# Shared expert of a gated attention and mixture-of-experts layer: gate and up products with held weights and 512 moving rows, in three parts

### Which function is being tuned?

```python
# x here: the 2048 normalized rows, 256 columns; M = 176, SH = 2
scores = jax.nn.sigmoid(x @ w_router)
... # choose 6 of 32 experts per row: combine[row, expert]
eo = jnp.einsum('etm,emh->eth', jax.nn.silu(x gate_w) * (x up_w), down_w)
routed = jnp.einsum('te,eth->th', combine, eo)
shared = jax.nn.silu(x @ sh_gate_w) * (x @ sh_up_w) @ sh_down_w   # 256 -> 352 -> 256
out = residual + jnp.tanh(g_ffn[0]) * (routed + shared)
```

### What does the change do?

The gate and up products are turned round. For all four batches of a group at once, 128 columns of the gate weight (and then of the up weight) are held, and the 512 transposed rows of the four batches move past them. The 352 hidden columns are covered in three parts, at 0, 128 and 224 (the last overlaps the second by 32). The result arrives with hidden columns on partitions, which is the form that the down product needs, so the three transposes of each batch and their copy are gone. Silu and the multiplication take three steps of 128x512 in place of four of 128x352. Down products alternate between two banks, 4 and 7. In the last group the multiplications of parts 1 and 2 stand inside the making of the tile table, the additions to the rows behind it, and a wait for the scores stands ahead of the ranks.

```diff
--- before.py
+++ after.py
@@ -57,9 +57,8 @@
 KNOWN_AT = TMP_AT + 1024
 X2T_AT = TMP_AT + TMP_SIZE
 SILU_AT = X2T_AT + GB * L
-HS_AT = SILU_AT + SHM
-HST_AT = HS_AT + SHM
-SHOUT_AT = HST_AT + 4 * P
+HST_AT = SILU_AT
+SHOUT_AT = HST_AT + SHP * GB * P
 ROUTER_AT = SHOUT_AT + L
 assert ROUTER_AT + KC * E <= ARENA
 
@@ -191,7 +190,7 @@
         scattered = [sem(f"scattered{i}") for i in range(AHEAD)]
         payload_free = sem("payload_free")
         gate_ready, silu_ready, sh_h_ready = sem("gate_ready"), sem("silu_ready"), sem("sh_h_ready")
-        sh_hT_ready, sh_hT_copied = sem("sh_hT_ready"), sem("sh_hT_copied")
+        up_ready = sem("up_ready")
         sh_ready, sh_copied = sem("sh_ready"), sem("sh_copied")
         sh_stored = [sem(f"sh_stored{b}") for b in range(GB)]
         sh_added = sem("sh_added")
@@ -261,6 +260,16 @@
 
             return (work, r * P + at) if r < 2 else (arena, CONV_AT + (r - 2) * P + at)
 
+        GATE_BANK, UP_BANK, DOWN_BANK = (5, 7, 5), 6, (4, 7)
+
+        def sh_hT(c, b=0, n=GB):
+
+            return win(arena, HST_AT + (c * GB + b) * P, [[1, n * P]])
+
+        def sh_out(b):
+
+            return bank[DOWN_BANK[b % 2]][:, 0:L]
+
         def context(g, s, i, n):
 
             return win(arena, CTX_AT + g * BLK * HD * GB + s * HALF * DH * GB + i,
@@ -424,7 +433,7 @@
                             pool.wait_ge(scattered[sent % AHEAD], sent // AHEAD * 16)
                         nth_of = b * TOPK + k
                         if g == NG - 1 and 0 < nth_of < GB * TOPK // 2:
-                            pool.wait_ge(sh_h_ready, g * GB + 1 + nth_of // 3)
+                            pool.wait_ge(sh_h_ready, g * SHP + 1 + nth_of // 4)
                         elif g == NG - 1 and nth_of:
                             pool.wait_ge(t_xT, 1 + (nth_of - GB * TOPK // 2) // 2)
                         nc.gpsimd.indirect_dma_start(
@@ -496,19 +505,15 @@
                         nc.scalar.copy(win(arena, CONV_AT + h * BLK * NP * GB, [[1, BLK * NP * GB]]),
                                        bank[2 + h % 2][:, 0:BLK * NP * GB]).then_inc(conv_copied, 1)
 
-                def silu(b):
-                    act.wait_ge(gate_ready, g * GB + b + 1)
-                    nc.scalar.activation(win(arena, SILU_AT, [[1, SHM]]), bank[5][:, 0:SHM], ACT.Silu).then_inc(silu_ready, 1)
-
-                def copy_sh_hT(g, b):
-                    act.wait_ge(sh_hT_ready, g * GB + b + 1)
-                    nc.scalar.copy(win(arena, HST_AT, [[1, SHP * P]]), bank[7][:, 0:SHP * P]).then_inc(sh_hT_copied, 1)
+                def silu(c):
+                    act.wait_ge(gate_ready, g * SHP + c + 1)
+                    nc.scalar.activation(sh_hT(c), bank[GATE_BANK[c]][:, :], ACT.Silu).then_inc(silu_ready, 1)
 
                 def copy_shared(g, b):
                     if g:
                         act.wait_ge(sh_stored[b], 16 * g)
                     act.wait_ge(sh_ready, g * GB + b + 1)
-                    nc.scalar.copy(win(*shout_at(b), [[1, L]]), bank[4][:, 0:L]).then_inc(sh_copied, 1)
+                    nc.scalar.copy(win(*shout_at(b), [[1, L]]), sh_out(b)).then_inc(sh_copied, 1)
 
                 if attend:
 
@@ -533,8 +538,6 @@
                                 win(bank[5 + p], b * L, [[P, BLK], [DH, NH], [1, DH]]))
                         last.then_inc(q_ready, 1)
                     empty_conv(range(HALF))
-                if route and g:
-                    copy_sh_hT(g - 1, GB - 1)
                 if attend and route:
                     empty_conv(range(HALF, HALF + 2))
                 if route and g:
@@ -563,12 +566,10 @@
                 if attend:
                     empty_conv(range(HALF + 4 if route else HALF, NH))
                 if route:
-                    for b in range(GB):
-                        if b < GB - 1 or not attend:
-                            copy_sh_hT(g, b)
-                        if b + 1 < GB:
-                            silu(b + 1)
-                        if b < GB - 1 and attend:
+                    for c in range(1, SHP):
+                        silu(c)
+                    if attend:
+                        for b in range(GB - 1):
                             copy_shared(g, b)
 
             group(-1, True, False)
@@ -720,19 +721,17 @@
                     sum_to_parts(s, 1).then_inc(pairs_summed, 1)
                     dve.wait_ge(pairs_summed, (g + 1) * 2 + s + 1)
 
-                def shared_times(b):
-
-                    dve.wait_ge(silu_ready, g * GB + b + 1)
-                    if b:
-                        dve.wait_ge(sh_hT_ready, g * GB + b)
-                    nc.vector.tensor_tensor(win(arena, HS_AT, [[1, SHM]]), win(arena, SILU_AT, [[1, SHM]]),
-                                            bank[6][:, 0:SHM], ALU.mult).then_inc(sh_h_ready, 1)
+                def shared_times(c):
+
+                    dve.wait_ge(silu_ready, g * SHP + c + 1)
+                    dve.wait_ge(up_ready, g * SHP + c + 1)
+                    nc.vector.tensor_tensor(sh_hT(c), sh_hT(c), bank[UP_BANK][:, :], ALU.mult).then_inc(sh_h_ready, 1)
 
                 def add_shared(b):
 
                     dve.wait_ge(sh_ready, g * GB + b + 1)
                     r = rows[:, g * GB + b, :]
-                    nc.vector.scalar_tensor_tensor(r, bank[4][:, 0:L], gates[:, 1:2], r, ALU.mult,
+                    nc.vector.scalar_tensor_tensor(r, sh_out(b), gates[:, 1:2], r, ALU.mult,
                                                    ALU.add).then_inc(sh_added, 1)
 
                 def choose():
@@ -844,20 +843,10 @@
                     if not attend:
                         spread_known()
                     place_rows(*chosen)
-                    if not attend:
-                        shared_times(1)
                 if route and not attend:
-                    add_shared(0)
-
-                    def meanwhile():
-                        shared_times(2)
-                        add_shared(1)
-
-                    describe_tiles(meanwhile)
+                    describe_tiles(lambda c: shared_times(c))
                     spread_tables()
-                    for b in range(2, GB):
-                        if b == 3:
-                            shared_times(3)
+                    for b in range(GB):
                         add_shared(b)
                 if attend:
                     times_q(1, (lambda: shared_times(1)) if route else None)
@@ -865,8 +854,6 @@
                         shared_times(2)
                     sum_to_parts(1, 0)
                     sum_rest(1)
-                    if route:
-                        shared_times(3)
                 return count[0]
 
             def describe_known(link):
@@ -963,7 +950,7 @@
                 chain(nc.vector.tensor_scalar(flat(full, E), flat(nt, E), 0.0, None, ALU.is_gt))
                 chain(nc.vector.tensor_scalar(flat(past, E), flat(run[src] + PAD, E), lane[:, 0:1], None, ALU.is_le))
                 chain(nc.vector.tensor_tensor(flat(pn, E), flat(past, E), flat(nt, E), ALU.mult))
-                between()
+                between(1)
                 nc.vector.tensor_reduce(flat(ex), flat(past, E), AX, ALU.add)
                 chain(nc.vector.tensor_reduce(flat(first), flat(pn, E), AX, ALU.add))
 
@@ -975,6 +962,7 @@
                 nc.vector.tensor_reduce(flat(a_e), flat(skip, E), AX, ALU.add)
                 chain(nc.vector.tensor_reduce(flat(n_e), flat(pn, E), AX, ALU.add))
                 chain(nc.vector.tensor_tensor(flat(first), flat(first), flat(a_e), ALU.subtract))
+                between(2)
                 off, top, start, meta = tmp(1), tmp(1), tmp(1), tmp(3)
                 chain(nc.vector.tensor_scalar(flat(off), lane[:, :], flat(first), float(P), ALU.subtract, ALU.mult))
                 chain(nc.vector.tensor_scalar(flat(top), flat(n_e), -float(P), 0.0, ALU.add, ALU.max))
@@ -1115,46 +1103,38 @@
                                                            source(2 * p + b, k), ident[:, :])
                         last.then_inc(ready, 1)
 
-                def shared_up(b):
-                    if b:
-                        pe.wait_ge(sh_h_ready, g * GB + b)
-                    for half in range(2):
+                def shared_up(c):
+
+                    for half, to in ((0, GATE_BANK[c]), (1, UP_BANK)):
+                        if c and half:
+                            pe.wait_ge(sh_h_ready, g * SHP + c)
                         for k in range(KC):
-                            last = nc.tensor.matmul(bank[5 + half][:, 0:SHM], x2T(b, k),
-                                                    shgu_sb[:, k, half * SHM:(half + 1) * SHM],
+                            at = half * SHM + SHP_AT[c]
+                            last = nc.tensor.matmul(bank[to][:, :], shgu_sb[:, k, at:at + P],
+                                                    win(arena, X2T_AT + k * P, [[KC * P, GB], [1, P]]),
```

(46 more changed lines are left out.)

### What does the profiler show before the change?

How to read it: one execution, slowest core, us unless ns; L and a number is a source line. 1 busy time by engine, 2 the same in 40 slices (tenths; PEclk the granted TensorE clock), 3 DMA queues, 4 the chain that set the end, 5 groups by cost and what they waited for, 6 DMA issues and landing times.

```text
span 512.8 us, 8791 instructions
## 1 busy us (share of the span) xinstructions
PE 435.5 (85%) x2162; PEld 330.4 (64%) x2162; DVE 303.5 (59%) x1162; ACT 201.7 (39%) x522; POOL 275.5 (54%) x226
## 2 busy tenths in 40 slices
PE   0936989999999687799999999999999999999600
PEld 0726768768767565477777777777777777777400
DVE  4999898998986665334444444444444444444156
ACT  4531734644642511134444444444444444444300
POOL 2000027748758737558766666666566666666700
PEclk9986999999999698789999999999999999999955
DMA  6999913323369876858767666667666666666599
GB/s 257 383 354 396 384 40 130 130 75 107 120 214 366 299 262 201 256 195 133 127 118 127 113 114 116 118 114 125 114 112 115 116 123 119 116 115 103 67 331 334
DMA packets 59462, 91.56 MB, mean 179 GB/s; under 512 B 6797, under 2 KB 50189, under 8 KB 59149
## 3 DMA queue, kind: packets, MB, share of 16 engines
q1 hardware_dynamic: 35759, 55.07, 31.9%
q0 software_dynamic: 20160, 29.11, 31.6%
q10 hardware_dynamic: 3486, 6.73, 3.9%
HBM read 47.87 MB, written 43.02 MB: 177 GB/s over the span
## 4 chain that ended last, share of the span: by engine, by line
PE 69%; DVE 16%; DMA 7%; ACT 4%; issue 3%; DVEq 0%; SPq 0%; POOL 0%; POOLq 0%; ACTq 0%
PE bank L1261 24%; PE bank L1280 18%; PE bank L1250 5%; PE bank L1271 4%; DVE arena L702 4%; PE bank L1123 4%; PE bank L1103 3%; PE bank L1144 3%; PE bank L1091 3%; DMA arena<-token_sums 2%; DMA token_sums<-shd_sb,dest 2%; DMA payload<-expert_lists 2%; PE bank L1092 1%; ACT payload L548 1%; DVE arena L659 1%
## 5 line engine op out<-in xcount | busy, mean ns | idle before, releaser
L430 POOL DMA_INDIRECT expert_lists<-payload,slots x96 | 103.5, 1078 | 116.2 <-DVE slots L809 77.8
L1261 PE MATMUL bank<-wgu,work 128*128 x432 | 148.1, 466 | 1.3 <-DVE work L1018 1.3
L1280 PE MATMUL bank<-wd,work 88*128 x432 | 111.9, 382 | 0.0
L1036 DVE TENSOR_TENSOR work<-work,bank 128x176 f32<-128x176 f32 x108 | 36.5, 338 | 121.8 <-ACT work L593 121.8
L1261 PEld LDWEIGHTS bank<-wgu,work 128*128 128x128 f32 x432 | 74.8, 193 | 25.4 <-issue 2.9
L593 ACT ACTIVATE work<-bank 128x176 f32<-128x176 f32 x108 | 34.2, 317 | 111.4 <-PE bank L1261 111.4
L1280 PEld LDWEIGHTS bank<-wd,work 88*128 88x128 f32 x432 | 73.9, 191 | 6.2 <-issue 0.2
L445 POOL DMA_INDIRECT token_sums<-shgu_sb,dest x35 | 54.5, 1558 | 29.8 <-ACT shgu_sb L608 25.5
L1018 DVE COPY work<-bank 128x256 f32<-128x256 f32 x108 | 45.8, 424 | 28.9 <-PE bank L1250 28.9
L445 POOL DMA_INDIRECT token_sums<-q_sb,dest x28 | 43.6, 1558 | 23.6 <-ACT q_sb L608 15.9
L702 DVE TENSOR_TENSOR arena<-arena,q_sb 128x448 f32<-128x448 f32 (+7 forms) x120 | 45.4, 456 | 1.7 <-ACT arena L496 1.6
(11 more groups left out here) (174 smaller groups left out, 569.5 us busy)
## 6 DMA issues: line engine op xcount, KB each, us to landing
payload<-expert_lists SPq DMA_DIRECT2D x108, 152.0 KB, 2.6
wgu<-w_gu SPq DMA_DIRECT2D x9, 704.0 KB
expert_lists<-blank SPq DMA_DIRECT2D x1, 5016.0 KB, 23.4
wgu<-w_gu SPq DMA_DIRECT2D x1, 4928.0 KB, 18.9
arena<-token_sums SPq DMA_DIRECT2D x9, 512.0 KB, 8.8
wd<-w_down SPq DMA_DIRECT2D x4, 704.0 KB
token_sums<-blank SPq DMA_DIRECT2D x1, 2304.0 KB, 26.6
token_sums<-blank SPq DMA_DIRECT2D x1, 2176.0 KB, 23.0
```

Of the source, the lines that this page charges most:

```text
L430: nc.gpsimd.indirect_dma_start(lists, bass.IndirectOffsetOnAxis(ap=slots[:, g % 2, b, k:k + 1], axis=0), pay[g % 2][:, b, :], None).then_i ...
L1036: nc.vector.tensor_tensor(win(work, H_AT + t % 2 * M, [[1, M]]), win(work, SG_AT + t % 2 * M, [[1, M]]), bank[2 + t % 2][:, M:2 * M], ALU. ...
L1261: last = nc.tensor.matmul(bank[2 + t % 2][:, 0:2 * M], xT_half(t, k), wgu[:, bass.ds(e * WGU_E + k * 2 * M, 2 * M)], start=(k == 0), stop= ...
L1280: last = nc.tensor.matmul(bank[6 + t % 2][:, 0:L], hT_half(t, c), wd[:, bass.ds(e * WD_E + c * L, L)], start=(c == 0), stop=(c == 1))
```

### How long did it take before?

| what | value |
|---|---|
| median of 3 runs | 513.12 us (513.07 to 515.66) |
| profiled execution, its own time | 514.59 us |
| span of the profile | 512.8 us |
| TensorE busy | 435.5 us (85%) |
| VectorE busy | 303.5 us (59%) |
| ScalarE busy | 201.7 us (39%) |
| GpSimd busy | 275.5 us (54%) |
| chain that ended last | TensorE 69%, VectorE 16%, DMA 7%, ScalarE 4% |
| 83 to 122 us (a group) | TensorE busy 36.70, VectorE 34.55, ScalarE 20.52; granted clock 1.00 |
| 161 to 183 us (head of the last group) | TensorE busy 16.15, VectorE 13.38; granted clock 0.77 |
| 200 to 208 us | TensorE busy 4.70; granted clock 0.61 |
| 230 to 300 us (tiles) | TensorE busy 70.00 of 70.00; granted clock 1.00 |

### What was expected?

TensorE was taken to bound the group ends and the tiles, VectorE's loop to hold up the last group's table. 3.5 us over three groups and about 5 us in the last: 513.1 - 8.5 = 504.5 us, range 500.5 to 509.5.

### Faster or slower?

About level: a run takes 0.49% less time than it did.

The changed kernel takes 512.65 us in the median (507.69 to 515.89, 20 runs), the kernel before 514.13 us (512.2 to 516.02, 20 runs). The ratio of the two is 0.9951 with a 95% interval from 0.993 to 0.9972, or 2.5 us less. Ratios here are of fast runs, without those over 1.5% above a kernel's fastest one: these are five of the changed kernel's twenty and none of the kernel before, and the medians of all runs are only 1.5 us apart (0.9971). The forecast was 504.5 us, a gain of 8.5 us.

A forecast was written before the change was run, and what follows sets the result against it.

The forecast's parts named there:

- The small steps: End of each group, set by TensorE: gate and up 0.85 us more, four sets of transposes 1.7 us less, down products unchanged.
- a new wait for the third multiplication: End of each group: TensorE waits for VectorE's third multiplication instead of the fourth; counted within 1.0 to 1.4 us gain per group.
- The three groups: Groups ahead of the last: gain of 1.0 to 1.4 us per group, 3.5 us over three.
- The last group: Tile table starts some 3.5 us earlier, and work behind it takes about 3.5 us instead of 5.5; about 5 us gained.
- one addition less: Last group's tile table: it keeps its length but for one addition fewer.
- The step that failed: Tiles behind the last group: bound by TensorE at an unchanged pace, so the earlier start moves the end by 8.5 us.
- The forecast's case on the other side: Slow first part delays ranks and table; earlier tile loads meet weight transfers and scatters longer: about 516 us, slower 0.03.
- The slow first part: Head of the last group: the first part's 512 columns at low clock could delay ranks and table; slower 0.03.

### Why was the prediction wrong?

**The small steps held.** The forecast let TensorE set the pace at the end of each group and counted 0.85 us more for gate and up, 1.7 us less for the transposes that go, and a new wait for the third multiplication. Gate and up of one group measured 0.82 us more (11.03 us of busy time instead of 10.21), and the new wait is there, with 0.72 us. The three groups were to give 3.5 us. TensorE's attention that stands behind the third group starts at 157.81 us instead of 161.34, 3.5 us earlier. Of this 1.1, 0.9 and 0.9 us come from the three groups and some 0.6 us from a first attention that ran faster in this execution, so the forecast's 1.0 to 1.4 us per group was a little too much and luck closed the sum.

The last group was to give about 5 us; it gave 4.3. Up to the tile table it gained 3.4 us, the table takes 0.8 us longer and not one addition less, and from the table to the last addition it takes 3.8 us instead of 5.5. In sum the last addition of the shared expert ends 7.8 us earlier (198.30 us instead of 206.11), against 8.5 foreseen.

**The step that failed** was the last one: that the tiles behind it are bound by TensorE and keep their pace, "so the start moves the end". The pace of 2.49 us per tile is as it was, but the last addition does not by itself start the tiles. They also need loaded rows, and those came later than before. Tile 12 was transposed 2.8 us earlier and not 7.8, and the total fell by 2.5 us (0.9951). The sum had no term for this wait. The trace of the kernel before has 8.88 us of DMA on its chain at this very place; after the change they are 15.68. The forecast's case on the other side, that earlier tiles would meet weights and scatters for longer, named this in part, but as the loss of the whole gain, from a late table (which came early), and with a small share.

**The main cause** is that GpSimd's scatters of the earlier groups became slower, and with them the first tile loads late. With the change VectorE has no idle time ahead of its multiplications of context pairs and starts them earlier against GpSimd's scatters. Beside each of two such rows of 16 multiplications one scatter now took 4.1 us instead of 0.96; with others of 3.1 to 3.7 us all 96 took 112.5 us instead of 103.5. The next groups' scatters wait for those to land. The third group's began 8.4 us later, and the first tile loads were issued at 195.99 us instead of 191.79, together with the last 2.5 MB of weights (196.26 us; before, 202.29). TensorE transposed one tile and then stood still for 7.97 us, with the DMA engines fully busy, and went on at a granted clock of 0.50. What shows the cause is a kernel with eight memsets of 0.06 us per group between these multiplications and no other edit: the scatters of 4.1 us fell to 0.96, the first load was issued at 190.56 us, and 4.8 us came back, 0.9857 of the kernel before. On the kernel before the same memsets did nothing (1.0). Both links of the chain were also tested singly. Without GpSimd's wait for landings between groups, and with the long scatters still there, the last scatters started 5.1 us earlier and the kernel took 0.9886; with the late weights moved out of the way but loads as late as ever it took 0.9883.

**How much each part of the change is worth** depends on this. With the memsets in, putting parts 1 and 2 of the last group ahead of the tile table cost 7.8 us (0.9857 to 1.0008); without them it cost 3.5 us (0.9951 to 1.002), or only 0.6 us by the medians of all runs of one series (514.18 and 514.77). In both of these variants the gain of the first three groups brought nothing in total, as the last group was 3.7 us longer than in the kernel before.

**The slow first part** in the last group, which the forecast had as a risk, is there: its eight records take 6.08 us at a mean granted clock of 0.59 (175 to 181.2 us), and VectorE waits 1.12 us for it. The table came early in spite of it; no run shows what a higher clock would have given there.

**On the port.** The Trainium skill's page "SBUF — State Buffer", section "Who interferes with whom", says that a VectorE instruction with two SBUF inputs contends with a GpSimd instruction that reads SBUF. The trace agrees for those that are held up: a scatter reads its slots from SBUF, and eight that met such a row ended 0.84 to 0.85 us behind it. The same section adds, as inferred, that `tensor_tensor` takes only the read interface while descriptor generation needs the write interface; by that alone a transfer would not be held up. Here a scatter took 4.14 us beside such instructions and 0.96 at the same place with memsets between them, so for indirect scatters the measurement decides that they are held up.

**What stays open.** Not each scatter beside such a row is held up: one began 1.2 us after the row's start and took 1.32 us, and in the kernel before four began in each of the two such rows, at other offsets, and took 0.96 to 1.35. Which instants let one in was not tried. Nor is it settled why the changed kernel's runs spread more (507.69 to 515.89 us) than those of the kernel before (512.2 to 516.02). A start that hangs on which transfer comes first would do that, and so would scatters that are held up in one execution and let through in another, but this was only argued. With it stays open how much of the 2.5 us is gained over all runs: in a second series of the changed kernel the medians of all runs were 514.18 and 514.06 us, at a ratio of 0.9953.

### What carries over to other kernels?

When a stage is shortened, look at everything that its successor waits for, not only at the last wait on the chain. A load that was early enough before becomes the limit, and it may be issued by an engine that the change never touches. Unbroken rows of VectorE instructions with two operands in SBUF held up some of GpSimd's indirect transfers here. A trace shows it as scatters of several times their usual length (4.1 us instead of 0.96) which all end at one distance behind the row, and a tiny memset in between is a cheap test and was the cure here. Big transfers that are needed late are better issued in pieces, one per step, than in one go where small urgent loads begin: here 2.5 MB in seven pieces behind the first tiles gave 5 us more (0.9857 to 0.9759).

### What was not expected of the hardware?

- An indirect scatter of 0.96 us took up to 4.15 us beside back-to-back VectorE multiplications with both inputs in SBUF. The eight scatters of 2.99 us and more in the traces before and after ended 0.84 to 0.85 us after the row, at rows of 2.9 to 6.2 us.
- A VectorE memset of 128x1, 0.06 us long, ahead of every second multiplication was enough to bring the scatters beside that row to 0.96 to 1.33 us, one of them at the same place in the row (2.83 and 2.86 us behind its start) where it had taken 4.14 us.
- The first 512-column part of the last group ran at a granted clock of 0.59 in the mean and took 6.08 us for gate and up.
